# Masked attention: masking half of the heads on Pool, after the exponential

**Trace summary.** How to read it: one execution, slowest core, us unless ns; L and a number is a source line. 1 busy time by engine, 2 the same in 40 slices (tenths; PEclk the granted TensorE clock), 3 DMA queues, 4 the chain that set the end, 5 groups by cost and what they waited for, 6 DMA issues and landing times. The chain is left out here.

```text
span 1708.5 us, 25417 instructions
## 1 busy us (share of the span) xinstructions
PE 1429.5 (84%) x8870; PEld 839.1 (49%) x8899; DVE 910.8 (53%) x2059; ACT 551.6 (32%) x975; POOL 274.0 (16%) x250
## 2 busy tenths in 40 slices
PE   7679999599981699999645579979799789999997
PEld 4346565356551589898434423333333334453544
DVE  3444452255548666665586566747473143636353
ACT  1123335122233333333313213636365522222221
POOL 1020000000005366550463100000000000101000
PEclk9879989799995799999767767989899989999999
DMA  6984320242205356551330563050500040000000
GB/s 154 186 194 67 97 75 2 87 142 75 74 15 182 108 167 179 176 167 39 125 110 25 64 110 94 1 62 1 62 1 1 15 187 0 12 0 12 0 12 12
DMA packets 74782, 132.22 MB, mean 77 GB/s; under 512 B 8579, under 2 KB 54396, under 8 KB 73404
## 3 DMA queue, kind: packets, MB, share of 16 engines
q1 hardware_dynamic: 64556, 114.58, 26.7%
q0 software_dynamic: 3744, 10.23, 2.3%
q10 hardware_dynamic: 6384, 6.10, 1.0%
HBM read 94.85 MB, written 35.65 MB: 76 GB/s over the span
## 5 line engine op out<-in xcount | busy, mean ns | idle before, releaser
L2502 DVE CUSTOM_DVE_ANT_0 c_masked<-c_bank,c_masks 128x512 f32<-128x512 f32 x256 | 165.6, 689 | 74.6 <-PE c_bank L2378 74.0
L2478 ACT ACTIVATE c_probs<-c_score 128x512 f32<-128x512 f32 x256 | 145.6, 602 | 109.6 <-PE c_score L2407 102.9
L1691 PE MATMUL e_h<-e_xh,m_w 128*128 128x256 f16 x736 | 125.8, 275 | 0.0
L1703 PE MATMUL e_y<-m_w,xT 128*128 x1104 | 124.1, 273 | 0.9 <-issue 0.5
L2695 DVE CAST f_high<-f_hf 128x512 bf16<-128x512 f32 x96 | 44.4, 462 | 144.8 <-ACT f_hf L2676 143.7
L2378 PE MATMUL c_bank<-c_ks,c_qs 65*128 65x512 f16 x256 | 112.8, 446 | 7.5 <-PEq L48 5.6
L804 DVE TENSOR_REDUCE a_mx<-a_max 128x4 f16<-128x512 f32 (+2 forms) x192 | 79.4, 463 | 73.3 <-PE a_max L590 72.5
L1703 PEld LDWEIGHTS e_y<-m_w,xT 128*128 128x128 f16 x1104 | 107.7, 98 | 14.3 <-issue 1.8
L2406 PE MATMUL c_score<-c_masks,ident 128*128 128x512 f16 x256 | 101.0, 395 | 10.9 <-DMA c_ks<-k_parts 10.3
L778 ACT ACTIVATE a_probs<-a_score 128x512 f32<-128x512 f32 x112 | 67.1, 599 | 126.9 <-PE a_score L623 126.9
L1691 PE MATMUL e_h<-e_xl,m_w 128*128 128x256 f16 x368 | 101.1, 275 | 0.0
(11 more groups left out here) (376 smaller groups left out, 2595.3 us busy)
## 6 DMA issues: line engine op xcount, KB each, us to landing
e_raw<-in_ffn_w SPq DMA_DIRECT2D x32, 352.0 KB, 3.1
m_w<-in_moe_w SPq DMA_DIRECT2D x16, 512.0 KB, 4.2
g_raw<-in_moe_w SPq DMA_DIRECT2D x16, 512.0 KB, 4.2
y_slots<-e_y ACTq DMA_DIRECT2D x23, 256.0 KB, 3.2
ffn_high<-e_raw_high SPq DMA_DIRECT2D x32, 176.0 KB, 2.5
ffn_low<-e_raw_low SPq DMA_DIRECT2D x32, 176.0 KB, 4.0
f_wl<-ffn_low SPq DMA_DIRECT2D x1, 5632.0 KB, 23.0
a_ks<-k_parts SPq DMA_DIRECT2D x16, 256.0 KB, 11.7
```

What stands on the lines that cost most here:

```text
L1691: last = pe.matmul(hb[g][:, n, :], weights(ws, base + (c * HID + hc * P), P), xs[:, half, c, :], start=first, stop=(ws == 1 and c == KD - 1))
L1703: last = pe.matmul(yb[half][:, s * D:(s + 1) * D], hs[:, half, hc, s * P:(s + 1) * P], weights(ws, base + (W_IN + hc * D), D), start=(hc = ...
L2478: act.activation(probs[:, n % 2, h, :], score[p % SCORE_BANKS][:, :], ACT.Exp).then_inc(exp_done.sem, 1)
L2502: dve.tensor_tensor_reduce(masked[:, u % 2, :], banks[u % MAX_BANKS][:, :], mask_q[:, t, :], 1.0, MASKED, ALU.add, ALU.max, mx[:, t, h:h + ...
```

**Starting point.**

| | before |
|---|---|
| median of 3 runs (lowest to highest) | 1708.65 us (1705.13 to 1709.74) |
| the profiled execution, its time | 1711.42 us |
| its span in the trace | 1708.5 us |
| TensorE (PE) busy | 1429.5 us, 84% |
| VectorE (DVE) busy | 910.8 us, 53% |
| ScalarE (ACT) busy | 551.6 us, 32% |
| Pool busy | 274.0 us, 16% |
| stretch 1145 to 1200 us: PE, DVE, ACT, Pool busy of 55 us | 54.32, 40.45, 33.53, 0.00 |
| stretch 1295 to 1350 us: PE, DVE, ACT, Pool busy of 55 us | 51.99, 7.10, 37.82, 3.34 |

**Computes.**

```python
Q = split_heads(q @ W_q + b_q)
K = split_heads(k @ W_k + b_k)
V = split_heads(v @ W_v + b_v)
scores = jnp.einsum('bhqd,bhkd->bhqk', Q, K) / math.sqrt(D_K)
scores = jnp.where(mask == 0, jnp.float32(-1000000000.0), scores)
attn = jax.nn.softmax(scores, axis=-1)
out = jnp.einsum('bhqk,bhkd->bhqd', attn, V)
out = out.transpose(0, 2, 1, 3).reshape(q.shape[0], -1, D_MODEL)
return out @ W_o + b_o
```

**Change tried.** For two heads of four in each step (`POOL_HEADS`) the mask product on TensorE is left out; after the exponential Pool takes the minimum of it and 1e30 and multiplies it by ones and zeros (`keep`, made once at the start of the stage). The weighted sum waits for both heads. Pool's bias addition moves into step 8 of each batch, its reciprocal root into step 0 of the next. In `MaskReady` the mask added for the maxima is shifted by its own row maximum, and the mask for the scores is multiplied by a scale of each query.

```diff
--- before.py
+++ after.py
@@ -990,13 +990,17 @@
         self.ready = ctx.semaphore("k_ready")
         self.counted = ctx.semaphore("k_counted")
         self.finished = ctx.semaphore("k_finished")
+        self.row_max = sb("row_max", [P, TILES], F16)
+        self.row_ready = ctx.semaphore("k_row_ready")
+        self.scale_ready = ctx.semaphore("k_scale_ready")
         self.stored = ctx.semaphore("k_stored")
 
     def sync(self, sp):
         sp.dma_start(self.mask[:, :, :, :], self.w["mask"]).then_inc(self.loaded, 16)
 
     def sync_end(self, sp):
-        sp.wait_ge(self.finished, 3)
+        sp.wait_ge(self.finished, TILES + 1)
+        sp.wait_ge(self.scale_ready, 1)
         sp.dma_start(self.ready_dram["mask"], self.added[:, :, :, :]).then_inc(self.stored, 16)
         sp.dma_start(self.ready_dram["q_scale"], self.q_scale[:, :]).then_inc(self.stored, 16)
         sp.wait_ge(self.stored, 32)
@@ -1006,7 +1010,13 @@
         dve.wait_ge(self.loaded, 16)
         dve.tensor_scalar(self.seen[:, :, :], self.mask[:, 1, :, :], 0.0, None, ALU.not_equal).then_inc(self.ready, 1)
         for n in range(2):
-            dve.tensor_scalar(self.added[:, n, :, :], self.mask[:, n, :, :], 0.0, MASKED, ALU.is_equal, ALU.mult).then_inc(self.finished, 1)
+            dve.tensor_scalar(self.added[:, n, :, :], self.mask[:, n, :, :], 0.0, MASKED, ALU.is_equal, ALU.mult).then_inc(self.row_ready, 1)
+        dve.wait_ge(self.row_ready, 1)
+        dve.tensor_reduce(self.row_max[:, :], self.added[:, 0, :, :], mybir.AxisListType.X, ALU.max).then_inc(self.row_ready, 1)
+        dve.wait_ge(self.row_ready, 3)
+        for t in range(TILES):
+            dve.tensor_tensor(self.added[:, 0, t, :], self.added[:, 0, t, :], self.row_max[:, t:t + 1].broadcast_to([P, SEQ]),
+                              ALU.subtract).then_inc(self.finished, 1)
 
     def tensor(self, pe):
 
@@ -1018,7 +1028,10 @@
 
     def vector_end(self, dve):
         dve.wait_ge(self.counted, 1)
-        dve.tensor_scalar(self.q_scale[:, :], self.bank[:, :], 1.0, DH ** -0.5, ALU.min, ALU.mult).then_inc(self.finished, 1)
+        dve.tensor_scalar(self.q_scale[:, :], self.bank[:, :], 1.0, DH ** -0.5, ALU.min, ALU.mult).then_inc(self.scale_ready, 1)
+        dve.wait_ge(self.scale_ready, 1)
+        dve.scalar_tensor_tensor(self.added[:, 1, :, :], self.added[:, 1, :, :], DH ** 0.5,
+                                 self.q_scale[:, :].unsqueeze(1).broadcast_to([P, TILES, SEQ]), ALU.mult, ALU.mult).then_inc(self.finished, 1)
 
 EXPERTS, HID = 8, 1024
 HC = HID // P
@@ -2304,7 +2317,9 @@
         masked = sb("masked", [P, 2, SEQ])
         mt = sb("mt", [H, SEQ], F16)
         probs = sb("probs", [P, 2, 4, SEQ])
+        keep = sb("keep", [P, TILES, SEQ], F16)
         MAX_BANKS, SCORE_BANKS = 3, 3
+        POOL_HEADS, LARGEST = 2, 1e30
         banks = [ctx.enter_context(nc.psum_tensor(f"c_bank{n}", [P, SEQ], F32)) for n in range(MAX_BANKS)]
         score = [ctx.enter_context(nc.psum_tensor(f"c_score{n}", [P, SEQ], F32)) for n in range(SCORE_BANKS)]
         u_bank = ctx.enter_context(nc.psum_tensor("c_u", [P, SEQ], F32))
@@ -2329,6 +2344,9 @@
         t_done = Signal(ctx, nc, "c_t_done", NS)
         exp_done = Signal(ctx, nc, "c_exp_done", NS)
         exp_read = Signal(ctx, nc, "c_exp_read", STEPS)
+        exp_masked = Signal(ctx, nc, "c_exp_masked", STEPS * POOL_HEADS)
+        exp_bounded = Signal(ctx, nc, "c_exp_bounded", STEPS * POOL_HEADS)
+        keep_ready = ctx.semaphore("c_keep_ready")
         early_loaded = ctx.semaphore("c_early_loaded")
         EARLY = 2
         chain = Chain(ctx, nc, "c_chain")
@@ -2363,10 +2381,27 @@
 
         @block.gpsimd
         def _(pool):
+            def zero_masked(i, n, m):
+
+                pool.wait_ge(exp_done.sem, exp_done.at(i, 4 * n + m + 1))
+                pool.tensor_scalar(probs[:, n % 2, m, :], probs[:, n % 2, m, :], LARGEST, None, ALU.min).then_inc(exp_bounded.sem, 1)
+                pool.wait_ge(exp_bounded.sem, exp_bounded.at(i, POOL_HEADS * n + m + 1))
+                pool.tensor_tensor(probs[:, n % 2, m, :], probs[:, n % 2, m, :], keep[:, n % TILES, :], ALU.mult).then_inc(exp_masked.sem, 1)
+
+            def turn(i, half, first, last):
+                for n in range(STEPS):
+                    for m in range(POOL_HEADS):
+                        zero_masked(i, n, m)
+                    if n == 0 and not first:
+                        norm.pool(pool, i - 1)
+                    if n == STEPS // 2:
+                        tail.pool_bias(pool, i, bo)
+
+            pool.tensor_scalar(keep[:, :, :], mask_k, 0.0, 1.0, ALU.is_equal, ALU.mult).then_inc(keep_ready, 1)
             pool.wait_ge(mine_loaded, 64)
-            with pool.Fori(0, B) as i:
-                tail.pool_bias(pool, i, bo)
-                norm.pool(pool, i)
+            pool.wait_ge(keep_ready, 1)
+            all_batches(pool, turn)
+            norm.pool(pool, B - 1)
 
         @block.tensor
         def _(pe):
@@ -2403,15 +2438,17 @@
                 if p >= SCORE_BANKS:
                     pe.wait_ge(exp_done.sem, exp_done.at(i, p - SCORE_BANKS + 1))
                 out = score[p % SCORE_BANKS][:, :]
-                pe.matmul(out, k["ident16"][:, :], mask_k[:, kt, :], start=True, stop=False)
+                if m >= POOL_HEADS:
+                    pe.matmul(out, k["ident16"][:, :], mask_k[:, kt, :], start=True, stop=False)
                 last = pe.matmul(out, stacks.kk[half][0:ROWS, h, kt * P:(kt + 1) * P], stacks.q[half][0:ROWS, h, :],
-                                 start=False, stop=True)
+                                 start=(m < POOL_HEADS), stop=True)
                 last.then_inc(t_done.sem, 1)
 
             def weighted(i, n):
 
                 g, kt = n // TILES, n % TILES
                 pe.wait_ge(exp_done.sem, exp_done.at(i, 4 * n + 4))
+                pe.wait_ge(exp_masked.sem, exp_masked.at(i, POOL_HEADS * (n + 1)))
                 if kt == 0 and g >= 1:
                     pe.wait_ge(tail.u_kept.sem, tail.u_kept.at(i, g))
                 for m in range(4):
```

**Predicted.** Pool's round was to replace TensorE as the attention stage's pace: +18 us in the last batch, some 5 us in the three others, +3 us for mask preparation, together +26 us, giving 1735 us, range 1718 to 1752.

**Effect.** New time over old: 1.0817, so slower.

The changed kernel takes 1849.6 us (median of 4 runs, 1844.3 to 1850.5), the kernel before 1709.2 us (4 runs): a ratio of 1.0817, 95% interval 1.0782 to 1.0852. The span of the profiled execution grows from 1708.5 to 1842.6 us, by 134 us.

What follows compares the result with a forecast made beforehand.

Steps and rivals of the forecast that it cites:

- TensorE paces the stage before, and a mask product is worth 0.22 us: Attention stage: TensorE sets the pace; dropping two mask products saves 0.44 us a step, 3.72 to 3.28 where maxima run.
- Pool becomes the pace: Attention stage: every weighted sum waits for four Pool instructions a step, one after another, 3.7 us for two heads.
- A round costs 2 x (0.52 + 1.17 + 0.16) = 3.7 us: Pool, two heads a step: bound at least 0.52 us, product 1.17, gaps 0.16 for each head.
- Where maxima run the step stays at 3.7 us, in the last batch it loses 0.85 us: Attention steps: no better than 3.72 us where maxima run; last batch 0.85 us worse a step, 16 x 0.85 = 14 us.
- The bias addition in Pool's full queue: Last batch: the bias addition, now in the middle of Pool's full queue, adds 2.35 us.
- The reciprocal root, queued behind step 0, costs 2 us in the last batch: Last batch: the reciprocal root waits in Pool's queue behind step 0, adding about 2 us.
- The preparation of the mask costs 3 us: Mask preparation: added row maximum, subtraction and product over 2048 elements, at least 1.22 us a pass, partly in idle gap: +3 us.

**Why the prediction was wrong.**

The forecast was 1735 us, range 1718 to 1752; the kernel took 1849.6 us. The direction and the mechanism were right; the price of the bound was mis-sized, and with it the round. **The main cause of the loss is Pool's round of four instructions one after another, 5.61 us a step, to which the weighted sums are held; the bound is 1.485 us of it, twice.** With a copy of the same columns in place of the bound, and everything else the same, the copy took 0.612 us and the kernel 1726.1 us: some 124 of the 140 us between the two kernels came back.

- *TensorE paces the stage before, and a mask product is worth 0.22 us.* Right. With two heads masked on neither engine, the step fell from 3.72 to 3.28 us where maxima run, as forecast, and in the last batch from 2.85 to 3.3 us to 2.6 to 3.1 us, which stays above the 2.41 us put down for TensorE alone. The kernel took 1696.2 us, 0.6% below the kernel before; more the change could not have brought with two heads.
- *Pool becomes the pace.* Right. The starts of the weighted sums in the last batch lie 5.61 us apart, and so do Pool's rounds. With the mask products put back on TensorE beside Pool's work they still did, at 1838.7 us; with one head on Pool instead of two the round fell below TensorE's step where maxima run, and the kernel took 1719.4 us.
- *A round costs 2 x (0.52 + 1.17 + 0.16) = 3.7 us.* **This step failed.** The product was sized right (1.153 us against 1.17), and so were the gaps of 0.08 us. The bound was priced by a Pool copy, as "at least 0.52 us", since both read one tensor, and that lower bound was then used as the price. A copy is no arithmetic: the bound took 1.485 us, a multiplication by 1.0 in its place 1.490 us, the copy 0.612 us. The round came to 2 x (1.485 + 1.153 + 0.17) = 5.6 us, 1.9 us a step more than forecast; over 64 steps that is 122 us, and the time was 115 us above the forecast. On this point a page of the Trainium skill bears, "GPSIMD Engine Reference", section "Engine selection": it has elementwise work with one input at roughly line rate. The copy agrees with that, the bound doesn't: 2.9 ns an element against 1.2, and the measurement decides. The same page of the Trainium skill, section "Elementwise — side-by-side cycle accounting", gives about 2.6 cycles an element where two tensors are read, an estimate of 1.11 us for 512 at its 1.2 GHz; the trace, at 1.153 us, agrees.
- *Where maxima run the step stays at 3.7 us, in the last batch it loses 0.85 us.* Wrong, and it followed from the failed term: with a round of 5.61 us the first three batches lost 30, 22 and 20 us, the last 39 us. The bias addition in Pool's full queue cost 2.35 us in the last batch (a step of 7.96 us among steps of 5.61), as forecast.
- *The reciprocal root, queued behind step 0, costs 2 us in the last batch.* Too small, and counted once where it stands in three passages between batches: the two heads in front of it took 5.5 us, and it began 4.8 us after its input was there, in each of the three. The passages grew by 7 to 8 us each, from 19.1 us. The bound's price is not all of that: with the copy in its place they still took 22.2 us each. After the first two about 6 us came back, because TensorE no longer waited there for the load of its third step's keys.
- *The preparation of the mask costs 3 us.* Nearly right: from the mask's arrival to the next work on VectorE it took 3.9 us longer (11.06 against 7.14).
- *TensorE's clock* was no term of the sum. It fell with the waits for Pool and at the passages: from 1180 to 1200 us it was granted 0.50, the lower level of 1.2 GHz, after TensorE had waited for the layer norm, and a step took 6.25 us with TensorE busy throughout. It cost little: 15 rounds of Pool and the bias addition make 86.6 us, and the batches took 84.1 to 89.2 us. With the mask products put back on TensorE the clock granted in the stage was 0.79 instead of 0.68, and the batches took 84.5 to 87.8 us. With Pool's bound replaced by the copy, the low clock still came for some steps of the middle batches, and the kernel took 1726.1 us nonetheless.

**What to carry to other kernels.**

Price an instruction by a row of the same engine and the same form: a copy, arithmetic with a constant and arithmetic with two tensors are three prices on Pool (0.61, 1.49 and 1.15 us for 512 columns here), and counting the tensors it reads ranks them wrongly. The trace before had no TENSOR_SCALAR row of Pool; the copy's row gave a lower bound. Where a row gives only that, carry it as one: ask at which price the forecast turns bad, and widen the range to that side. Before work moves to an idle engine, put its whole round, instruction after instruction, against the step that it has to keep up with: one head a step hid behind TensorE where maxima run, two doubled the last batch's step.

**What the hardware showed that was not expected.**

Pool's bound with a constant, in float32 and in place, was slower than its product of two tensors, 1.485 against 1.153 us for 128 x 512. The instruction that makes the ones and zeros, with two constants on 2048 columns of float16, took 7.12 us, 3.5 ns a column.

VectorE's normalization, which reads and writes the on-chip memory that Pool works in, is longer beside some of Pool's instructions and not beside others. Its line before and after (min/median/max ns, first and last start):

```profile
L139 DVE TENSOR_SCALAR c_xn<-c_xs,c_mean_var,c_rstd x16: 399/402/2434, 1125.2 to 1360.1; 128x256 f32<-128x256 f32 x16
L139 DVE TENSOR_SCALAR c_xn<-c_xs,c_mean_var,c_rstd x16: 400/688/1317, 1164.4 to 1498.5; 128x256 f32<-128x256 f32 x16
```

The median grew, but the sum of the sixteen fell from 12.5 to 11.2 us. Before, the first of each of the first three batches stood beside Pool's bias addition of 2.35 us and took 2.43 us, the others 0.40 to 0.41 us. After, the bias addition stands elsewhere: the last of each of these batches begins with Pool's product of 1.15 us and takes 1.32 us, while one that lies wholly beside the bound takes 0.40 us. The masked maximum, which reads scores that TensorE has just made, took 0.689 us before and 0.688 us after, beside a busy Pool. In both slow cases the normalization ended 0.15 us after Pool's instruction of two tensors. No run changed this alone, so the reason stays open.
